# The shared layers of a four-layer residual stack as seven block products for four batches

### What is the reference?

```python
# x: [8, 256, 1024]
x = x + einsum('bsi,boi->bso', x, weight0[ids0])
x = x + einsum('bti,oi->bto', x, W1) + b1 + 2 * einsum('btr,bro->bto', einsum('bti,bir->btr', x, A1[ids1]), B1[ids1])
x = x + einsum('bsi,oi->bso', x, W2) + b2 + coeff[:, None, None] * einsum('bsi,bio->bso', x, 2 * mask - 1)
x = x + einsum('bsd,od->bso', x, W3) + b3 + einsum('bsr,bor->bso', einsum('bsd,brd->bsr', x, A3[ids3]), B3[ids3])
```

### Which lines change?

Seven block products, two groups, two halves.

Batches go in two groups of four. For a group, a shared layer is a matrix of 1024 by 1024 times one of 1024 by 1024 (features by tokens); each is cut in 2 x 2 blocks, the token halves being the two pairs of the group. The layer is computed by Strassen's scheme in Winograd's form: seven products of 512 by 512 weight blocks by 512 token columns (A11, A12, S1, S2, S3, S4, A22) with block sums of the weights (S1 to S4) and of the activations (T1 to T4), and partial results that ScalarE carries from a bank to the residual (`begin_sum`) and VectorE adds up (`finish_sum`). The identity matrix is added to the diagonal of the weights, so that the residual comes out of the product. In group 0 the 14 half-block weight units of a layer are summed, split and also stored to device memory (high and low part); group 1 loads both parts from there. W2 is no longer resident: a unit of it is loaded for each output tile and token half. Layer 0 adds the residual tile in one operation instead of two. Loops are unrolled in the program.

```diff
-PAIRS = BATCHES // PAIR
-RING = 4
...
-                    nc.vector.tensor_tensor(tile(resid, o), banks[bank][:, :], tile(act_hi[0], o).bitcast(F32),
-                                            ALU.add).then_inc(half_sum, 1)
-                    dve.wait_ge(half_sum, OT * p + o + 1)
-                    nc.vector.tensor_tensor(tile(resid, o), tile(resid, o), tile(act_lo[0], o).bitcast(F32),
-                                            ALU.add).then_inc(tile_drained, 1)
...
-            with pe.Fori(0, PHASES) as f:
...
-                    shared_tile(o, range(KT)).then_inc(units_done, 1)
...
+GROUPS, HALVES, PAIR = 2, 2, 2
+QUAD = HALVES * PAIR
...
+RAW, HI, AUX = 6, 4, 2
+OWN = QUAD * OT
+TILES = HALVES * OT
+PRODUCTS = 14
+GROUP_UNITS = 2 * (OWN + PRODUCTS)
+FIRST_UNIT = (0, OWN, OWN + PRODUCTS, 2 * OWN + PRODUCTS)
 LORA_SCALE = {1: 2.0, 3: 1.0}
...
+ORDER = [("A11", 0), ("A11", 1), ("A12", 1), ("A12", 0), ("S1", 1), ("S1", 0), ("S2", 1), ("S2", 0),
+         ("S3", 1), ("S3", 0), ("S4", 1), ("S4", 0), ("A22", 1), ("A22", 0)]
+SOURCE = {"A11": (0, 0), "A12": (0, 1), "S1": (1, 1), "S2": (0, 0), "S3": (1, 1), "S4": (0, 1), "A22": (1, 1)}
+M_ORDER = [2, 3, 0, 1]
+BEGUN = {"A11": (1, 1), "S1": (2, 2), "S2": (1, 2), "S3": (2, 1)}
+FINISHED = [(1, 1), (2, 2), (1, 2), (2, 1)]
...
+        kept_hi = [nc.dram_tensor(f"kept_hi{n}", [PRODUCTS, P, UNIT], F32, kind="Internal").ap() for n in range(2)]
+        kept_lo = [nc.dram_tensor(f"kept_lo{n}", [PRODUCTS, P, UNIT], F32, kind="Internal").ap() for n in range(2)]
...
+            def load_shared(g, layer, i, w):
+                name, half = ORDER[i]
+                u = unit(g, layer, i)
+                if g == 0:
+                    if name == "S1":
+                        if layer == 3:
+                            sp.wait_ge(merged, OWN)
+                        sp.dma_start(aux_slot(half), w[(2 + 0) * 2 + half, :, :]).then_inc(aux_loaded[half], 16)
+                    bi, bj = SOURCE[name]
+                    load_unit(u, w[(2 * bi + bj) * 2 + half, :, :])
+                else:
+                    slot_free(u)
+                    sp.dma_start(lo_slot(u).bitcast(F32), kept_lo[layer // 2][i, :, :]).then_inc(raw_loaded[u % RAW], 16)
+                    sp.wait_ge(units_done, u - HI + 1)
+                    sp.dma_start(hi_slot(u).bitcast(F32), kept_hi[layer // 2][i, :, :]).then_inc(hi_loaded[u % HI], 16)
...
+            def spill(layer, i):
+                u = unit(0, layer, i)
+                pool.wait_ge(split_ready, split_units(0, layer, i))
+                pool.dma_start(kept_hi[layer // 2][i, :, :], hi_slot(u).bitcast(F32)).then_inc(spilled_hi[u % HI], 16)
+                pool.dma_start(kept_lo[layer // 2][i, :, :], lo_slot(u).bitcast(F32)).then_inc(spilled_lo[u % RAW], 16)
...
+            def begin_sum(g, layer, name, m):
+                a, b = bank_sets(layer)
+                half, j = BEGUN[name]
+                i = AT[name, m // 2]
+                if m % 2:
+                    act_e.wait_ge(units_done, unit(g, layer, i) + 1)
+                else:
+                    act_e.wait_ge(half_done, PRODUCTS * shared_layer(g, layer) + i + 1)
+                act_e.wait_ge(t_summed, 8 * shared_layer(g, layer) + T_SUMS_BEFORE[name])
+                o = HT * (half - 1) + m
+                identity(val_tile(o, j - 1), (b if name == "S1" else a)[m][:, :],
+                         bias[:, (layer - 1) * OT + o:(layer - 1) * OT + o + 1]).then_inc(sum_begun, 1)
...
+            def shared_sum(layer, i):
+                name, half = ORDER[i]
+                if (name, half) not in SUMMED:
+                    return
+                u = unit(0, layer, i)
+                slot, other = raw_slot(u), aux_slot(half)
+                ones = one[:, :].unsqueeze(1).broadcast_to([P, 2, P])
+                dve.wait_ge(raw_loaded[u % RAW], 16 * (u // RAW + 1))
+                def with_ones(ap):
+                    return tt(diagonal(ap, half), diagonal(ap, half), ones, ALU.add)
+                if name in ("A11", "A22"):
+                    with_ones(slot).then_inc(summed_weights, 1)
+                elif name == "S1":
+                    dve.wait_ge(aux_loaded[half], 16 * (layer // 2 + 1))
+                    step(tt(other, other, slot, ALU.add))
+                    with_ones(other).then_inc(summed_weights, 1)
+                elif name == "S2":
+                    step(with_ones(slot))
+                    tt(other, other, slot, ALU.subtract).then_inc(summed_weights, 1)
+                elif name == "S3":
+                    step(tt(slot, slot, other, ALU.subtract))
+                    with_ones(slot).then_inc(summed_weights, 1)
+                else:
+                    tt(slot, slot, other, ALU.subtract).then_inc(summed_weights, 1)
+            def shared_weight(layer, i):
...
+            def drain(g, layer, t):
+                j, o = 1 - t // OT, t % OT
+                dve.wait_ge(units_done, unit(g, layer, 2 * t + 1) + 1)
                 if layer == 0:
+                    if g:
+                    if g:
+                        dve.wait_ge(val_loaded[t], 16)
+                    tt(val_tile(o, j), own_bank(layer, t)[:, :], val_tile(o, j), ALU.add).then_inc(own_drained, 1)
...
+                    return val_tiles(o, j).rearrange("p k (b n) -> p k b n", b=PAIR)
+                def t(n):
+                    return f32_pair(slots[f"T{n}"], k).rearrange("p (k b) n -> p k b n", b=PAIR)
+                a, b = ((tiles(k, 1), tiles(k, 0)), (tiles(HT + k, 1), t(1)),
+                        (tiles(HT + k, 1), tiles(k, 1)), (tiles(HT + k, 0), t(2)))[n]
+                tt(dst, a, b, ALU.subtract).then_inc(t_summed, 1)
+            def t_lo(g, layer, n, i):
+                dve.wait_ge(t_hi, 8 * shared_layer(g, layer) + 2 * n + i + 1)
+                s = SLOTS[g, layer][f"T{n + 1}"]
+                tt(parts(s, 2 * i, 1), f32_pair(s, 2 * i), parts(s, 2 * i, 0).bitcast(F32),
+                   ALU.subtract).then_inc(t_split, 1)
...
+            def finish_sum(g, layer, n):
+                half, j = FINISHED[n // HT]
+                m = M_ORDER[n % HT]
+                a, b = bank_sets(layer)
+                dve.wait_ge(lora_added, 4 * HT * shared_layer(g, layer) + n + 1)
+                dve.wait_ge(sum_begun, begun_at(g, layer, (half, j), m))
+                v = val_tile(HT * (half - 1) + m, j - 1)
+                tt(v, (b if (half, j) in ((1, 1), (1, 2)) else a)[m][:, :], v, ALU.add).then_inc(sum_done, 1)
...
+            def own_layer(g, layer):
+                for t in range(TILES):
+                    if t:
+                        drain(g, layer, t - 1)
+                    for i in (2 * t + HI - 1, 2 * t + HI):
+                        if i >= OWN:
+                            if g == 0:
+                                shared_sum(layer + 1, i - OWN)
+                                shared_weight(layer + 1, i - OWN)
                         else:
+                            own_weight(g, layer, i)
+                            if layer == 2 and i + 1 < OWN:
+                                merge(g, i + 1)
+                        if i == 2 * t + HI - 1 and t:
+                            result_lo(g, layer, t - 1)
+                    if layer == 0 and g == 0 and t < OT:
+                        first_lo(OT + t)
+                    if layer == 0 and g == 1 and t < HT:
+                        next_lo(TILES - HT + t)
+                    if t == LORA_FROM:
+                        lora_a_part(g, layer + 1)
+                    if LORA_FROM <= t < LORA_FROM + QUAD:
+                        lora_b_part(g, layer + 1, t - LORA_FROM)
...
+            def next_weights(g, layer, i):
+                n = i + HI - 1
+                if n < PRODUCTS:
+                    if g == 0:
+                        shared_sum(layer, n)
+                        shared_weight(layer, n)
+                elif layer == 1:
+                    own_weight(g, 2, n - PRODUCTS)
+                elif g + 1 < GROUPS:
+                    own_weight(g + 1, 0, n - PRODUCTS)
...
+            def shared(g, layer):
+                next_group = layer == 3 and g + 1 < GROUPS
+                for n in range(2):
+                    for i in range(2):
+                        t_sum(g, layer, n, i)
+                next_weights(g, layer, 0)
+                for i in range(2):
+                    t_lo(g, layer, 0, i)
+                next_weights(g, layer, 1)
+                next_weights(g, layer, 2)
+                product_lo(g, layer, 1)
+                for i in range(2):
+                    t_sum(g, layer, 2, i)
+                product_lo(g, layer, 0)
+                for i in range(2):
+                    t_sum(g, layer, 3, i)
+                for i in range(2):
+                    t_lo(g, layer, 1, i)
+                finish_sum(g, layer, 0)
+                finish_sum(g, layer, 1)
+                for i in range(2):
+                    t_lo(g, layer, 2, i)
```

(164 more changed lines are left out.)

992 lines of the change are left out of this document (588 added, 404 removed).

### What did one profiled run look like?

How to read it: one execution, slowest core, us unless ns; L and a number is a source line. 1 busy time by engine, 2 the same in 40 slices (tenths; PEclk the granted TensorE clock), 3 DMA queues, 4 the chain that set the end, 5 groups by cost and what they waited for, 6 DMA issues and landing times.

```text
span 784.1 us, 14165 instructions
## 1 busy us (share of the span) xinstructions
PE 766.3 (98%) x4992; PEld 704.6 (90%) x4992; DVE 536.2 (68%) x593; ACT 362.6 (46%) x426; POOL 19.7 (3%) x40
## 2 busy tenths in 40 slices
PE   2999999999999999999999999999999999999998
PEld 2998889988999889998899988999889998899886
DVE  5767779854586687975457667897456775799631
ACT  5435457541354455743234445664324444576410
POOL 1011000001000000000100000000010000000000
PEclk9999999999999999999999999999999999999999
DMA  7688534543666443553556634464275563445311
GB/s 256 226 223 324 178 115 160 168 161 106 242 189 219 138 156 107 168 186 121 198 188 188 222 108 160 134 209 149 63 273 168 168 214 99 169 144 184 107 54 54
DMA packets 43028, 131.24 MB, mean 167 GB/s; under 512 B 6664, under 2 KB 8712, under 8 KB 43016
## 3 DMA queue, kind: packets, MB, share of 16 engines
q1 hardware_dynamic: 38664, 118.51, 45.8%
q0 software_dynamic: 3200, 10.50, 3.9%
q10 hardware_dynamic: 1152, 2.10, 0.8%
HBM read 122.70 MB, written 8.39 MB: 167 GB/s over the span
## 4 chain that ended last, share of the span: by engine, by line
PE 94%; DMA 2%; SPq 1%; DVE 1%; issue 1%; ACT 0%; DVEq 0%; ACTq 0%
PE bank L556 29%; PE bank L557 29%; PE bank L558 29%; PE bank L606 4%; DMA raw<-w_dram 2%; PE bank L616 2%; SPq L174 1%; DVE w_lo L377 0%; DMA pair_ids<-ids_dram 0%; ACT w_hi L249 0%; SPq L184 0%; SPq L162 0%; DVE resid L405 0%; DVE resid L408 0%; SPq L171 0%
## 5 line engine op out<-in xcount | busy, mean ns | idle before, releaser
L556 PE MATMUL bank<-act_hi,w_hi 128*128 128x256 f32 (+1 forms) x1536 | 490.7, 319 | 14.6 <-DVE w_lo L377 14.4
L557 PE MATMUL bank<-act_lo,w_hi 128*128 128x256 f32 (+1 forms) x1536 | 490.3, 319 | 0.0
L558 PE MATMUL bank<-act_hi,w_lo 128*128 128x256 f32 (+1 forms) x1536 | 489.7, 319 | 0.0
L556 PEld LDWEIGHTS bank<-act_hi,w_hi 128*128 128x128 f32 x1536 | 293.6, 191 | 33.8 <-DVE w_lo L377 14.4
L558 PEld LDWEIGHTS bank<-act_hi,w_lo 128*128 128x128 f32 x1536 | 293.6, 191 | 20.3
L557 PEld LDWEIGHTS bank<-act_lo,w_hi 128*128 128x128 f32 x1536 | 293.8, 191 | 18.1
L377 DVE TENSOR_TENSOR w_lo<-raw,w_hi 128x1024 fp32r<-128x1024 f32 x128 | 156.0, 1223 | 132.8 <-ACT w_hi L249 132.0
L249 ACT ACTIVATE w_hi<-raw 128x1024 fp32r<-128x1024 f32 x128 | 134.5, 1056 | 221.4 <-PE bank L558 195.3
L265 ACT ACTIVATE act_hi<-resid 128x512 fp32r<-128x512 f32 (+1 forms) x96 | 60.7, 632 | 135.5 <-DVE resid L411 96.1
L411 DVE SCALAR_TENSOR_TENSOR resid<-bank,bias,resid 128x512 f32<-128x512 f32 (+1 forms) x96 | 70.4, 748 | 56.0 <-PE bank L616 48.5
L377 DVE TENSOR_TENSOR act_lo<-resid,act_hi 128x512 fp32r<-128x512 f32 (+1 forms) x104 | 71.1, 686 | 17.7 <-ACT act_hi L265 11.2
(11 more groups left out here) (21 smaller groups left out, 159.3 us busy)
## 6 DMA issues: line engine op xcount, KB each, us to landing
raw<-w_dram SPq DMA_DIRECT2D x128, 512.0 KB, 4.0
raw<-mask_dram SPq DMA_DIRECT2D x64, 512.0 KB, 3.4
lora_b_raw<-lb_dram SPq DMA_DIRECT2D x128, 64.0 KB, 2.2
merged<-x_dram SPq DMA_DIRECT2D x24, 256.0 KB, 3.2
out_dram<-resid POOLq DMA_DIRECT2D x24, 256.0 KB, 2.4
w_sb<-w_dram POOLq DMA_DIRECT2D x8, 512.0 KB, 6.0
resid<-x_dram ACTq DMA_DIRECT2D x8, 256.0 KB, 5.9
out_dram<-resid SPq DMA_DIRECT2D x8, 256.0 KB, 2.1
```

Of the source, the lines that this page charges most:

```text
L556: nc.tensor.matmul(out_ap, hi, x_hi, start=(k == 0), stop=False)
L557: nc.tensor.matmul(out_ap, hi, x_lo, start=False, stop=False)
L558: last = nc.tensor.matmul(out_ap, lo, x_hi, start=False, stop=(close and k == KT - 1))
```

### What were the times without the change?

| what | value |
|---|---|
| time, median of 3 (lowest to highest) | 787.99 us (786.32 to 788.28) |
| span of the profiled execution | 784.1 us |
| TensorE matmul, busy | 766.3 us (98%), 4992 |
| VectorE, busy | 536.2 us (68%), 593 |
| ScalarE, busy | 362.6 us (46%), 426 |
| TensorE on the chain that ended last | 94% |
| granted TensorE clock | 9 tenths or more in all 40 slices |
| moved by DMA | 131.24 MB, mean 167 GB/s |

### Did it help?

Change in run time: +3.6%.

The changed kernel takes 816.46 us (median; 814.71 to 816.65) where the kernel before takes 787.96 us (786.32 to 788.28): a ratio of 1.0363, 95% interval 1.0348 to 1.0378. The profiled execution has a span of 812.9 us, 28.8 us more than the 784.1 us before.

The account below looks back on a forecast made before the run. TensorE was taken to bound the kernel: 788 us, less 43 for fewer shared products, plus 1 for the opening and 24 for TensorE waits on VectorE, gave 770; predicted 769 us, range 748 to 790.

Parts of the forecast that it names:

- the count of products: Shared layers: products of 512 columns fall from 1536 to 1344, all on the path, 192 x 0.227 = 43 us less.
- where the loss would be: Masked own-weight stage: VectorE needs 6.4 us a tile against TensorE's 5.7; 10 to 15 us waits per group, about 24 us.
- the stage's start: Ahead of the masked stage on VectorE: last four block sums with low parts, 4 x 1.4 us, while TensorE already runs.
- the length of the stage: Masked stage: 16 tiles instead of 8, whose gap units prepared ahead had covered; VectorE 100 us against TensorE's 91.
- only brief waits in the shared layers: Shared layers: about 79 us of VectorE work against 88 us of TensorE, so TensorE waits only briefly.
- longer opening: Kernel start: two more input tiles must be split first, about 1 us more.
- The rival: Masked stage and block-product bank hand-overs: fixed VectorE and ScalarE order adds some 50 us, 795 us; slower given 0.13.
- Memory traffic: Weight copies to memory and back: added traffic falls in stages with long unit times, given nothing.

### Why was the prediction wrong?

**The main cause.** The change made the kernel 28.5 us slower (816.46 us against 787.96) because VectorE, in the masked own-weight stage, works through one serial chain with a stop for ScalarE at almost every step, and TensorE has to follow it: the two stages take 121.6 and 122.8 us where TensorE alone needs 92.2, 60 us more in all, against 38.1 us gained in the shared layers. The stops have two places. Each merge of signs and W2 is made only one unit ahead of the split that needs it, so VectorE stands 0.5 us for the high part of the unit it has just merged (7.09 us a tile instead of 5.93); with merges two ahead and nothing else changed the kernel took 798.85 us. And the block sums at the end of layer 1 each wait 0.70 us for their high part; with the next sum put into that wait and nothing else changed it took 799.40 us. With both it took 781.85 us (0.9941 of the kernel before, interval 0.9923 to 0.9958), and with the low-rank tables also loaded one batch at a time 772.16 us (0.9830, interval 0.9799 to 0.9862). The block products themselves, their sums, the copies of weights in memory and the unrolled program were all still in that kernel.

**Right: the count of products.** 192 fewer products of 512 columns were to give 43 us. The shared layers went from 396.0 to 357.8 us, 38.1 us less, and in three of the four they took 87.5 to 88.3 us against 2 x 49.4 before, about 11 us less each. The fourth, layer 3 of the first group, took 94.4 us.

**Right: where the loss would be; wrong: its size.** The prediction named the masked stage, VectorE as the engine that holds TensorE there, and the block sums that come ahead of it, and set 24 us of waits for two groups. It was 60, which is 36 of the 47 us by which the forecast was off. This is the step that failed. It added up mean durations: 2 x 1.22 + 2 x 1.28 + 0.75 + 0.69 = 6.4 us a tile. VectorE does that work in 5.93 us, since each operation starts some 0.08 us before the one ahead of it ends by the profile. So the work was over-estimated by 0.5 us a tile, and the order under-estimated by 1.16 us a tile, as the waits between the engines inside the stage were left out altogether: the sum held no term for the time between a merge and the split that needs ScalarE in between. Such a term could be read from the diff (`merge(g, i + 1)` directly before `own_weight(g, layer, i + 1)`, with one drain or low part between) and from the 1.05 us of a high part. The Trainium skill, page "TensorE: Matmul & The Clock Gate", section "Architectural detail: the array is 16× 32×32, not 1× 128×128", says that ScalarE and VectorE work through their queues strictly in order. The runs agree: VectorE stood 0.70 us before the low part of a block sum with the next block sum behind it, and where the two were exchanged it did that next sum in the same time.

**Wrong: the stage's start.** The prediction put the last four block sums ahead of the stage, at 4 x 1.4 us. Four do fall behind TensorE's entry, but they are the end of a chain of twelve, each with 0.70 us of waiting, and all twelve push the masked stage back: the split of the fourth unit began 14 us after TensorE entered the stage, in the kernel before 3 us (114.98 against 112.3 us). With the next sum put into each wait the stages became 8.3 and 8.2 us shorter, which is all of 12 x 0.70 us. A stage twice as long does not make up a late start when VectorE is slower than TensorE throughout.

**Half right: the length of the stage.** The prediction said that 16 tiles in a row would show a gap that 8 had covered. With the merges of the kernel before put one unit ahead (808.32 us), VectorE is about as slow per unit (3.64 us), and the kernel loses 5.3 to 5.6 us a stage of 8 tiles, 22 us for the same 64 units for which the changed kernel loses 60. The late start is worth 16.5 us of the difference, as the two stages shrank by that when the block sums alone were changed (799.40 us); the low-rank splits inside the stage (4 x 1.26 us and more) and the stage's length are not parted by any run. In the run with all three edits (772.16 us) 7.2 and 9.4 us a stage remain over TensorE's 92.2. An estimate of VectorE's overload there is 16 x (5.93 - 5.76) us, as TensorE needs 46.1 / 8 = 5.76 us a tile (the forecast's 5.7 came from a window whose 169 products include those cut by its edges), and 4 x 1.26 us of low-rank splits, 7.8 us together. That part of the prediction, VectorE simply having too much to do, is thus worth some 8 us a stage, or 17 us, of its 24.

**Wrong: only brief waits in the shared layers.** In layer 3 of the first group TensorE stood 4.3 us for the split of the low-rank product, and then ran some 5 us at the half clock. Together this is nearly all of the 94.4 us against 88. VectorE came late out of the masked stage. Its first difference of activations (L799) starts 2.2 us after TensorE entered layer 1 (at 108.9 us), and 7.0 us after it entered layer 3 (at 318.8 us); the same operations then follow in both layers at the same distances (timelines of VectorE, kernel after):

```profile
111.13 2.35 DVE L799 TENSOR_TENSOR act_f<-val 128x1024 f32<-128x1024 f32 x2
...
130.89 1.38 DVE L835 TENSOR_TENSOR lora_h<-bank,lora_h 32x512 fp32r<-32x512 f32 x2
...
325.74 2.36 DVE L799 TENSOR_TENSOR act_f<-val 128x1024 f32<-128x1024 f32 x2
...
345.50 1.38 DVE L835 TENSOR_TENSOR lora_h<-bank,lora_h 32x512 fp32r<-32x512 f32 x2
```

With all three edits the stop was still 4.3 us and the distance still 7.0 us, and no run changed this.

**Left out: the end.** After the last product 8.3 us pass instead of 3.3. The last store is not what takes longer: it is issued 1.0 us after the last product's end (805.64 us), in the kernel before 0.8 us (781.66), and lands at 807.9 us, 5.0 us before the end of the trace; before, it landed 0.4 us before the end. The kernel after issues it from GpSimd's queue and not from SyncE's, and the last thing to end is a DRAIN in GpSimd's queue, up to 812.7 us (view of line 136 from 800 us on, durations in ns, then the start):

```profile
L136 POOLq DRAIN  x1: 7082/7082/7082, 805.6 to 805.6; - x1
```

In the kernel before, GpSimd's DRAIN took 3.0 us at 594 us, while the other engines worked. It took 7.1 us in every run of the changed kernel but that with two units of W2 a group, where it took 9.9 us and the end 11.1. No run changed the store's queue, so that this queue is the reason is argued and not shown. The prediction had no term for the end. Its 1 us for a longer opening did not show (14.3 us against 14.4), and 2.0 us more in layer 0, also without a term, were not taken further.

**The rival.** The strongest way to the other side was put as: fixed order on VectorE and ScalarE makes each step between them a stop, some 50 us in all, 795 us. That was the mechanism, in the masked stage and in the block sums ahead of it, at 60 us; at the hand-over of banks in the block products, the second place that the rival named, TensorE waited 0.4 us in all. A slower kernel had been given a chance of 13%.

**Memory traffic.** It was given nothing, and rightly where it was tested: without 28 of 32 loads of W2 the kernel took 818.51 us, and the masked stages were as long as with them. What traffic did cost was hidden: four tables of 512 KB and four of 64 KB, loaded at once ahead of the masks in one queue, stopped TensorE for 6.1 and 5.3 us, once a masked stage, as soon as VectorE was quick enough to need the masks; spreading them gave 9.7 us.

### What carries over to other kernels?

When two engines hand one unit back and forth (merge, high part, low part), count the time between an engine's own steps on a unit, not only its work: here 1.06 us of ScalarE behind 0.70 us of cover cost 0.5 us a unit, and one more unit of distance removed it with the same work. An engine that is a few per cent too slow for a stage carries every microsecond of a late start to the end of it, so before a stage is made twice as long, see what stands ahead of it on that engine. A faster order then uncovers the next wait (here that for the masks, 9.7 us), so look once more before judging the idea by its first time.

### What did the runs show of the hardware?

TensorE's clock fell after waits. Timeline of TensorE in the kernel after, at the start of the first masked stage:

```profile
202.84 0.28 PE L972 MATMUL bank<-act,w_hi 128*128 128x256 f32 x1
202.96 0.28 PE L973 MATMUL bank<-act,w_lo 128*128 128x256 f32 x1
206.84 0.55 PE L971 MATMUL bank<-act,w_hi 128*128 128x256 f32 x1 [3.60 <-DVE w_lo L688]
...
208.26 0.41 PE L971 MATMUL bank<-act,w_hi 128*128 128x256 f32 x1
208.48 0.41 PE L972 MATMUL bank<-act,w_hi 128*128 128x256 f32 x1
```

Products that started 0.12 us apart start 0.22 us apart after 3.6 us without work. The window around it (window, us, busy time of TensorE, its weight loads, VectorE, ScalarE, GpSimd, clock, DMA share, GB/s) has a granted clock of 0.66, a mean of the two levels 2.4 and 1.2 GHz:

```profile
203.10:210.10 7.00, 3.40 (x17) 3.29 (x16) 4.66 (x8) 2.99 (x5) 0.00 (x0) 0.66 0.50 152
```

The trace of the kernel after has three such stretches of 6.8 us before its end, each of which begins inside one of the waits of 3.6 to 4.3 us; TensorE's work at half clock in them costs at most 3 x 3.4 = 10 us, and less where it would have waited for VectorE anyway. The 21 waits of 0.35 to 0.51 us between the products of the masked stage left the clock at 1.00 in the window 212 to 290 us. The Trainium skill, page "TensorE: Matmul & The Clock Gate", section "HAM oscillation — how this bites in real kernels", describes the same for waits on DMA: gaps of some microseconds between blocks of products bring the clock down, and the products after them start at the lower level. These traces agree, with waits for VectorE as the gaps.

Shorter waits can do it too. In the run of 799.40 us, with the next block sum put into each wait of 0.70 us, TensorE waited 0.50 and 1.77 us, 5 us apart, and then had half the clock for 3.4 us (its timeline, and the window behind it):

```profile
280.73 0.36 PE L967 MATMUL bank<-act,w_hi 128*128 128x256 f32 x1 [0.50 <-DVE w_lo L688]
285.60 0.38 PE L967 MATMUL bank<-act,w_hi 128*128 128x256 f32 x1 [1.77 <-DVE w_lo L688]
```

```profile
285.90:289.40 3.50, 3.50 (x19) 3.50 (x18) 2.98 (x4) 2.60 (x3) 0.00 (x0) 0.51 0.39 133
```

In the kernel after, waits of the same 0.50 and 1.77 us, at 286.8 and 291.7 us, left it at 1.00. So the length of a wait does not settle it in these traces.

Successive operations of VectorE overlap in the profile: 1.22 us of a split that starts at 242.88 us ends at 244.10, and the merge starts at 244.02. The sum of the mean durations of the masked stage's loop therefore came out 8% over its pace (6.43 against 5.93 us). The Trainium skill, page "VectorE: DVE Perf Modes", section "The DRAIN you can't avoid", says that a next operation that is not held starts earlier than the end of the flush behind the one ahead. In this trace it starts 0.08 us before the profiled end of that one; whether that end is the end of the flush, no run here shows.
